# Rows of an expert turned by a transposing DMA on half-word planes in place of the tensor engine

**Trace summary.** How to read it: one execution, slowest core, us unless ns; L and a number is a source line. 1 busy time by engine, 2 the same in 40 slices (tenths; PEclk the granted TensorE clock), 3 DMA queues, 4 the chain that set the end, 5 groups by cost and what they waited for, 6 DMA issues and landing times.

```text
span 2640.3 us, 64629 instructions
## 1 busy us (share of the span) xinstructions
PE 2606.9 (99%) x22036; PEld 2322.2 (88%) x22036; DVE 1775.5 (67%) x6667; ACT 1514.1 (57%) x3339; POOL 1434.6 (54%) x1561
## 2 busy tenths in 40 slices
PE   8999999999999999999999999999999999999998
PEld 7888888888888888888888888888888888888887
DVE  8999999999999976764444455545554555445553
ACT  7899999999999983333333333333333333333332
POOL 6777777777777740000000156666666666666664
PEclk9999999999999999999999999999999999999999
DMA  4333333333333324222222244444444444444433
GB/s 127 96 92 95 94 94 94 91 94 93 96 90 95 102 74 153 96 96 96 95 95 95 83 93 88 73 84 84 89 77 82 84 87 80 79 85 83 85 63 40
DMA packets 197402, 237.20 MB, mean 90 GB/s; under 512 B 20976, under 2 KB 167792, under 8 KB 196976
## 3 DMA queue, kind: packets, MB, share of 16 engines
q1 hardware_dynamic: 146848, 165.35, 20.2%
q0 software_dynamic: 49152, 67.14, 16.1%
q10 hardware_dynamic: 1104, 0.79, 0.1%
HBM read 130.44 MB, written 102.76 MB: 88 GB/s over the span
## 4 chain that ended last, share of the span: by engine, by line
PE 91%; DVE 6%; issue 2%; ACT 0%; POOL 0%; DMA 0%; SPq 0%; DVEq 0%; ACTq 0%
PE bank L1147 40%; PE high L1168 21%; PE high L459 7%; PE bank L435 4%; PE low L481 4%; PE low L399 3%; PE high L470 3%; PE low L413 3%; DVE sc L782 2%; PE low L1132 2%; PE high L493 2%; PE low L390 1%; PE low L424 1%; DVE kT L762 1%; PE high L509 1%
## 5 line engine op out<-in xcount | busy, mean ns | idle before, releaser
L1147 PE MATMUL bank<-xhi,whi 128*128 128x512 f32 x1536 | 605.2, 394 | 0.2
L1147 PE MATMUL bank<-xhi,wlo 128*128 128x512 f32 x1536 | 598.3, 390 | 0.0
L1147 PE MATMUL bank<-xlo,whi 128*128 128x512 f32 x1536 | 597.9, 389 | 0.0
L1091 POOL DMA_INDIRECT out<-yo,idx x256 | 422.7, 1651 | 297.4 <-DVE yo L1446 206.2
L1071 POOL DMA_INDIRECT inp<-normed_rows,idx x256 | 280.2, 1094 | 427.8 <-DVE xlo L1407 315.0
L1257 ACT ACTIVATE nbias<-bank 128x512 f32<-128x512 f32 x384 | 229.1, 597 | 439.1 <-PE bank L1147 439.1
L782 DVE CUSTOM_DVE_ANT_0 sc<-bank,nbias 128x128 f32<-128x128 f32 x2048 | 451.8, 286 | 4.5 <-PE bank L435 3.4
L1263 ACT ACTIVATE hhi<-nbias 128x512 fp32r<-128x512 f32 x384 | 242.7, 632 | 362.9 <-DVE nbias L1421 362.8
L1428 DVE TENSOR_TENSOR hlo<-nbias,hhi 128x512 fp32r<-128x512 f32 x384 | 265.9, 692 | 270.2 <-ACT hhi L1263 270.2
L1168 PE MATMUL high<-whi,hlo 128*128 128x256 f32 x1520 | 430.2, 283 | 0.0
L1168 PE MATMUL high<-wlo,hhi 128*128 128x256 f32 x1520 | 430.2, 283 | 0.0
(11 more groups left out here) (123 smaller groups left out, 4578.4 us busy)
## 6 DMA issues: line engine op xcount, KB each, us to landing
xt<-in_x SPq DMA_DIRECT2D x128, 128.0 KB, 2.2
ct<-in_ctx SPq DMA_DIRECT2D x64, 256.0 KB, 3.0
x_rows<-x SPq DMA_DIRECT2D x128, 128.0 KB, 2.8
normed_rows<-x SPq DMA_DIRECT2D x128, 128.0 KB, 1.7
normed_rows_transposed<-x2T SPq DMA_DIRECT2D x128, 128.0 KB, 1.8
inp<-normed_rows_transposed SPq DMA_DIRECT2D x32, 512.0 KB, 5.4
res<-x_rows SPq DMA_DIRECT2D x32, 512.0 KB, 4.9
out<-yo SPq DMA_DIRECT2D x32, 512.0 KB, 3.3
```

Of the source, the lines that this page charges most:

```text
L1091: pool.indirect_dma_start(out=out_rows, in_=yo[q % 2][:, r, :], in_offset=None, out_offset=bass.IndirectOffsetOnAxis(ap=idx_e[es][:, q * R ...
L1147: last = pe.matmul(bank[:, :], w[k][ws][:, c * F + f * P:c * F + (f + 1) * P], x[s][:, c, :], start=m == 0, stop=m == len(parts) - 1)
```

**Timings so far.**

| | us |
|---|---|
| median of 3 runs | 2641.7 |
| lowest and highest | 2641.43, 2642.01 |
| profiled execution, its own time | 2642.07 |
| its span (first to last instruction) | 2640.3 |

**Change tried.** The rows of an expert are no longer turned by PE. A transposing DMA, which works on two-byte elements, turns them between two SBUF buffers, and the two half-words of each number are put together again afterwards.

- In the attention phase POOL makes from each normalised row `x2` a row `x2w` of 512 half-words: the 256 low halves, then the 256 high halves (`split_words`, after `residual`). SP stores `x2w`, so that `xn_d` holds half-word planes; a row still has 1 KB. `second_norm` now waits for the split of the batch two before instead of its store.
- POOL gathers the same 1 KB rows into `inp`, and now waits for `turned`, the end of the DMA that turned step n.
- SP turns: `turn_words(n + 1, q)` waits for the gather and for `joined` (one buffer `words`, 4 KB on each partition), and then turns `inp` (128 x 2048 half-words) into `words`, with one DMA of 512 KB.
- DVE joins: `join_words` waits for it and copies low and high halves, 1024 half-words on each partition and copy, with a step of two into `slots`, from where ACT's `slots_hi` and DVE's `slots_lo` read.
- PE has no `slots_T`.
- On ACT and DVE, `slots_hi` and `join_words`, `slots_lo` stand ahead of `out_half` (in the first expert step ahead of `finish`); the last shared step has the join ahead of `finish`.
- SP's loads of weights stand behind the turnings of the loop: those of expert 1 behind turning 1, those of experts 2 to 15 one each in the steps with q = 2, 3 and 0.

```diff
+        x2w = [sb(f"x2w{s}", [P, 2 * D], u16) for s in range(2)]
...
             def store_rows(b, s):
                 sp.wait_ge(x1_done, b + 1)
                 sp.dma_start(x1_d[b], x1[s % 2][:, :]).then_inc(x1_st[s % 2], 16)
-                sp.wait_ge(x2_done, b + 1)
-                sp.dma_start(xn_d[b], x2[s % 2][:, :]).then_inc(x2_st[s % 2], 16)
+                sp.wait_ge(x2w_done, b + 1)
+                sp.dma_start(xn_d[b], x2w[s % 2][:, :]).then_inc(x2_st[s % 2], 16)
...
+            def split_words(b, s):
+                pool.wait_ge(x2_done, b + 1)
+                wait(pool, x2_st[s % 2], 16 * (rounds(b, s, 2) - 1))
+                pool.tensor_copy(x2w[s % 2][:, :].rearrange("p (h d) -> p h d", h=2),
+                                 x2[s % 2][:, :].bitcast(u16).rearrange("p (d h) -> p h d", h=2)
+                                 ).then_inc(x2w_done, 1)
...
                     if live(b - 1):
                         residual(b - 1, s - 1)
+                    if live(b - 2):
+                        split_words(b - 2, s - 2)
...
             def second_norm(b, s):
                 dve.wait_ge(rstd2, b + 1)
                 wait(dve, x2t_done, b - 1)
-                wait(dve, x2_st[s % 2], 16 * (rounds(b, s, 2) - 1))
+                wait(dve, x2w_done, b - 1)
...
+    words = sb("words", [P, Q * 2 * DC, P], u16)
+    slots = sb("slots", [P, DC, N])
...
+        def turn_words(n, q):
+
+            m = n - SH
+            sp.wait_ge(xg_ld[q % 2], 16 * R * rounds(m, q % 2))
+            wait(sp, joined, m)
+            sp.dma_start_transpose(words[:, :, :], inp[q % 2][:, :, :].rearrange("p r d -> p (r d)").bitcast(u16)
+                                   ).then_inc(turned, 16)
...
+            if isinstance(n, int) and n == SH - 1:
+                turn_words(SH, 0)
...
             shared_steps(sp, shared_body)
-            store(SH - 1, 1)
-            for e in range(1, E):
-                for k in range(3):
-                    load_weight(e, k)
+            for m in range(E * Q):
+                e, q = m // Q, m % Q
+                if m < E * Q - 1:
+                    turn_words(SH + m + 1, (q + 1) % Q)
+                if m == 0:
+                    store(SH - 1, 1)
+                    for k in range(3):
+                        load_weight(1, k)
+                if q != 1 and 2 <= m < Q * (E - 2) + 1:
+                    load_weight((m - 2) // Q + 2, (m - 2) % Q)
...
-            wait(pool, xt_done, used)
+            wait(pool, turned, used)
...
-            if below(e, E - 1) or q < Q - 1:
-                slots_T(n + 1, (q + 1) % Q)
             up(n, q % 2, es, 2, None)
             up(n, q % 2, es, 3, None)
...
+        def join_words(n):
+
+            dve.wait_ge(turned, 16 * (n - SH + 1))
+            dve.wait_ge(xhi_done, n)
+            halves = words[:, :, :].rearrange("p (r h c) b -> p h c r b", h=2, c=DC)
+            for h in range(2):
+                last = dve.tensor_copy(
+                    slots[:, :, :].bitcast(u16).rearrange("p c (r b h) -> p h c r b", r=R, h=2)[:, h, :, :, :],
+                    halves[:, h, :, :, :])
+            last.then_inc(joined, 1)
...
             product(n, 1)
             hidden_lo(n, s, 1)
+            if below(e, E - 1) or q < Q - 1:
+                join_words(n + 1)
+                slots_lo(n + 1, (q + 1) % Q)
             if final:
                 late_row(n - 1, 1)
...
-            if below(e, E - 1) or q < Q - 1:
-                slots_lo(n + 1, (q + 1) % Q)
             product(n, 2)
```

More of the change, by code:

```diff
@@ L28 @@
 u32 = mybir.dt.uint32
+u16 = mybir.dt.uint16
 ALU = mybir.AluOpType
@@ L189, in attention_phase @@
         x2_done = sem("x2_done")
+        x2w_done = sem("x2w_done")
         x2t_done = sem("x2t_done")
@@ L959, in ffn_phase @@
     we_done = sem("f_we_done")
-    xt_done = sem("f_xt_done")
+    turned = sem("f_turned")
+    joined = sem("f_joined")
     xhi_done, xlo_done = sh.xhi_done, sh.xlo_done
@@ L1064, in gather @@
         def gather(n, e, es, q):
-            ready, used = count(pool, e + 1), count(pool, n - SH - 1)
+            ready, used = count(pool, e + 1), count(pool, 16 * (n - SH - 1))
             pool.wait_ge(gidx_done, 1)
@@ L1068, in gather @@
                 pool.wait_ge(idx_done, ready)
-            wait(pool, xt_done, used)
+            wait(pool, turned, used)
             for r in range(R):
                 pool.indirect_dma_start(
-                    out=inp[q % 2][:, r, :], out_offset=None, in_=xn_rows,
+                    out=inp[q % 2][:, r, :].bitcast(u16), out_offset=None, in_=xn_rows,
                     in_offset=bass.IndirectOffsetOnAxis(ap=idx_e[es][:, q * R + r:q * R + r + 1], axis=0),
@@ L1125, in tensor @@
     def tensor(pe):
[L1126 to L1134, removed]
         def up(n, s, ws, f, weights_in):
@@ L1190, in shared_body @@
             down(n - 1, 1 - s, 1, None, True)
-            if not below(n, SH - 1):
-                slots_T(n + 1, 0)
             up(n, s, 1, 2, None)
@@ L1237, in slots_hi @@
         def slots_hi(n, q):
-            act.wait_ge(xt_done, n - SH + 1)
+            act.wait_ge(joined, n - SH + 1)
             wait(act, gu_done, FC * (n - 1))
-            act.activation(xhi[q % 2][:, :, :], x_ps[:, :, :], ACT.Copy).then_inc(xhi_done, 1)
+            act.activation(xhi[q % 2][:, :, :], slots[:, :, :], ACT.Copy).then_inc(xhi_done, 1)
         def out_half(n, e, es, q):
@@ L1301, in expert_body @@
             hidden_hi(n, s, 1)
+            if below(e, E - 1) or q < Q - 1:
+                slots_hi(n + 1, (q + 1) % Q)
             if final:
@@ L1307, in expert_body @@
                 out_half(n - 1, e - 1, 1 - es, Q - 1)
-            if below(e, E - 1) or q < Q - 1:
-                slots_hi(n + 1, (q + 1) % Q)
             hidden(n, 2)
@@ L1414, in slots_lo @@
             wait(dve, gu_done, FC * (n - 1))
-            dve.tensor_tensor(xlo[q % 2][:, :, :], x_ps[:, :, :], xhi[q % 2][:, :, :].bitcast(fp32),
+            dve.tensor_tensor(xlo[q % 2][:, :, :], slots[:, :, :], xhi[q % 2][:, :, :].bitcast(fp32),
                               ALU.subtract).then_inc(xlo_done, 1)
@@ L1468, in shared_body @@
                 routing(n)
+            if not below(n, SH - 1):
+                join_words(n + 1)
             finish(n - 1, 1 - s)
@@ L1571, in program @@
     x1_d = nc.dram_tensor("x1_rows", [B, S, D], fp32).ap()
-    xn_d = nc.dram_tensor("normed_rows", [B, S, D], fp32).ap()
+    xn_d = nc.dram_tensor("normed_rows", [B, S, 2 * D], u16).ap()
     xT_d = nc.dram_tensor("normed_rows_transposed", [P, B, DC, S], fp32).ap()
```

**After the run.** Run time went down by 1.6%.

| | us |
|---|---|
| before, median of 4 runs | 2641.86 |
| after, median of 4 runs | 2599.41 (2597.84 to 2599.99) |
| ratio after / before, with its 95% interval | 0.9839 (0.982 to 0.9858) |
| profiled execution of after, its own time | 2598.96 |
| its span | 2597.1 |

Faster by 42.4 us; 51.7 were forecast. One run of before, at 14289.39 us, stands in no interval; the median of its other three is 2641.7.

The account below looks back on a forecast made before the run. PE was taken to bound the expert steps, with PE, DVE and ACT all above 90% in attention. 2642.07 - 55.7 + 4 = 2590.4, so 2590.0 us was forecast, own range 2586 to 2596, 8 in 10 within 2580 to 2630.

Parts of the forecast that it names:

- a stall for each expert: Rival: with X between 9 and 12 us the tightest of four expert steps stalls; 2629 us at X = 11; chance 0.08.
- Removed, 55.7: Expert steps on PE: 64 turnings of 0.87 us leave the path, 55.7 us, the whole gain.
- Join: DVE in each expert step: two half-word copies, 1.4 to 2.4 us, 2.4 taken, ending at +11.2.
- Moved forward: Expert steps: slots work goes ahead of `out_half`, which ends at +14.5; block 2's `product` isn't delayed, 1.3 us slack remain.
- Turning, X: Transposing DMA's time in expert steps: 5.4 us taken, bounds 3.3 and 27, hidden under PE's matmuls by some 3 us.
- the tight step: Expert step with q = 1, where POOL waits for scatters: gathered rows land latest, leaving X about 8.8 us, elsewhere 11.8.
- The rival of slow turning: Turning DMA replaces PE as the expert step's clock, from X = 12 us; about 3390 us at X = 27; chance 0.15.
- the 8 us that the forecast named: Sign to look for in the changed profile: turnings land within 8 us.
- Scatter and gather later: POOL in expert steps: both lie 2.1 to 3.1 us later; rows land at +14.0 to +15.0, or +0.3 to +1.3.
- Start: First expert steps: `finish` behind join and `slots_lo` delays the last rows; costs 4.7 or 2.9 us, 4 taken, once.
- Split: POOL in the attention phase: `split_words` takes 0.611 us a batch, inside idle time, nothing added to the path.
- the sum itself: Whole kernel: profiled 2642.07 us less 55.7 removed plus 4 at the first expert steps gives 2590.4; 2590.0 forecast.

Follow-up runs that it names:

- e10: e6 with the join, `slots_hi` and `slots_lo` put back behind `out_half`, as in the kernel before; 2601.06 us, ratio 0.984.
- e5: The changed kernel with each turning replaced by a plain DMA copy of the same 512 KB, nothing turned; 2596.15 us, ratio 0.9827.
- e9: e6 with each turning made twice, the second after the first has landed; 2645.89 us, ratio 1.0008.
- e3: The changed kernel with expert 1's weight loads issued behind turning 2 instead of turning 1; 2596.76 us, ratio 0.9831.
- e6: The changed kernel with 48 more long-met semaphore waits at the head of PE's stream; 2586.02 us, ratio 0.9787.
- e7: The changed kernel with 216 more long-met semaphore waits at the head of PE's stream; 2593.63 us, ratio 0.9819.
- e12: e6 with POOL's wait for the last shared stores moved from its third gather to its first scatter; 2585.2 us, ratio 0.9784.
- e2: The changed kernel with 24 more long-met semaphore waits at the head of PE's stream; 2609.73 us, ratio 0.9868.

**Why the prediction was right, and where it missed.**

The direction and the mechanism were right, and the time came out 9.4 us later. It lies in the range of 8 in 10 (2580 to 2630), but 3.4 us above the forecast's own (2586 to 2596); that the wider one holds it is in part luck, since it was widened for a stall for each expert, which did not come. By its own steps:

- *Removed, 55.7.* Right: 16.66 in place of 17.53, in all steps but those at the back-edges and one at the start.
- *Join.* 1.4 to 2.4 was given and 2.4 taken. Two copies take 1.39, so the low end holds; the nearest row (0.685) was the right neighbour for 0.752.
- *Moved forward.* Right: `product` of block 2 is not late in any step behind the first experts, and e10 shows what it costs if it is.
- *Turning, X.* 5.4 was taken. The measured median is 4.3, but in the tight step, for which the 5.4 was meant, 5.6; one join in 64 waited. The Trainium skill's 1309 ns for each block, VectorE: DVE Perf Modes, section The three transpose paths, would have made an estimated 20.9 us of it; the measurement decides, and gives 4.3 us for 16 blocks. The Trainium skill's page Advanced Engine Details and Errata, section X-Bar Transpose (TRN2), has such transfers as fast as plain ones, which is nearer: the plain copy of e5 landed in 2.9, so turning cost half as much again. The rival of slow turning is out. One argument against it was too strong: before's own list of transfers has two loads of 512 KB, once each, at 6.1 and 6.9 us, and the very first turning took 10.1, beyond the 8 us that the forecast named, though no join waited for it.
- *Scatter and gather later.* Put some 1 to 2 us too late. In after the turning of the tight step's rows starts 0.7 to 1.8 us before that step begins (forecast: +0.3 to +1.3), the others at +12.2 to +13.4, by their medians (+14.0 to +15.0); `out_half` ends at +12.8 to +13.4 (+13.5 to +14.5). The +0.5 of e9 is of a kernel whose turnings last longer.
- *Start.* 4 taken, 3.25 measured, by the chain that was forecast: `finish` ended 1.1 us earlier (the short join), the turning took 2.1 longer than its 5.4, so that it came out so close is in part luck. Why it is 7.46 in that place stays open (e3).
- *Split.* 0.610 for 0.611, and it went into POOL's idle time.
- *What failed* is the sum itself: it has no term for the back-edges of `expert_steps`. The forecast took PE's stream to be 512 transposes shorter and otherwise unchanged. 9.8 us went there in place of 1.0.

Put together from the profiled executions: 2642.07 - 55.7 + 3.25 (start) + 8.8 (back-edges, 9.8 less 1.0) + 0.76 (offset at the very start) = 2599.2, where 2598.96 was measured. Nothing larger is left over.

That the jump's cost is one of fetching instructions rests on the gaps and on the packets of q8: the gaps are "issue", they stand behind the jump, 24 instructions move them by six matmuls, each ends 1.3 to 1.5 us behind a packet in after, and in e6, e7 and e12, where no packet comes at the jumps, there is no gap. The Trainium skill, Runtime: NRT & Kernel Launch, section Instruction fetch mechanics, tells of such a stall: instructions come in blocks, and a taken branch to one that isn't held has to wait for it. The trace agrees with it in the blocks, 16,384 bytes each, and in the wait, with 3.5 us from the jump to the end of the stall. It stays open by which rule a loop is held or fetched anew, and whether the kernel before would gain from a shift (it was not run; at most its 1.0 us). Where e6's 1.7 us at the start of the attention phase come from stays open too; the waits alone don't make them, since in e9 to e12, which have the same 48, the shared steps begin between 1.6 us before and 1.2 us behind those of e6.

**What to carry to other kernels.**

When instructions are taken out of an engine that bounds the time and runs in a hardware loop, look at its first instructions behind each back-edge for "issue" in the chain, and count the instruction packets between the back-edges: where the loop starts in the stream decided here between 2586 and 2610 us. 48 waits that were long met repaired it, 24 made it worse, so the number has to be tried. Price a transfer by the step in which it is tight, not by its median: a turning that took 4.3 us in most steps took 5.6 in that one, and up to 7.4 behind another. A move of work to another engine needs its place in that engine's order checked as well, since the same join, with `slots_hi` and `slots_lo`, behind `out_half` cost 15 us.

**What the runs showed of the hardware.**

PE's clock can fall after a wait of 2 us. In e9 PE was busy throughout and the granted clock 1.00 up to the wait of 2.04 us ahead of 1980.67; it was 0.63 in the stretch behind it and 0.99 after that, by busy time by stretch (columns as in the earlier trace rows):

```profile
1960.00:1978.00 18.00, 18.00 (x103) 15.89 (x102) 8.53 (x12) 5.30 (x9) 10.88 (x9) 1.00 0.93 159
1980.60:1985.20 4.60, 4.53 (x13) 3.54 (x14) 3.17 (x6) 1.75 (x3) 3.75 (x3) 0.63 0.79 133
1985.20:1987.90 2.70, 2.70 (x13) 2.20 (x12) 1.79 (x3) 1.23 (x2) 2.40 (x2) 0.99 1.03 180
```

In e2, the same view, it was 0.50, the lower of the two levels (1.2 GHz), behind the back-edge shown above, and matmuls started every 0.43 us instead of 0.23:

```profile
2030.00:2043.00 13.00, 13.00 (x82) 11.73 (x81) 8.20 (x13) 5.17 (x9) 7.66 (x7) 1.00 0.69 121
2046.90:2050.00 3.10, 3.06 (x8) 2.38 (x8) 1.22 (x1) 0.00 (x0) 2.49 (x3) 0.50 0.70 64
```

So a stall can cost more than its own length: that back-edge idles 2.7 us and costs 5.90, while the cheapest of e2 idles 2.5 and costs 2.97. The length of the wait doesn't decide it: in after the granted clock stayed at 1.00 behind the 2.9 us of the first experts (1535.5 to 1541.0), and in e2 behind the longest wait at a back-edge, 3.16 us (2324.3 to 2328.0).
